# A gated linear attention block with an RWKV feed-forward: late weight blocks, weight loads, first iteration and last turn in another order, and each tile's turn behind all seven products

## What was changed

Blocks 34 and 35 of the weights are staged in the attention stage (turns 9 and 10 take three instead of two), so the middle loop's turn 0 has none. In the attention stage ScalarE's high half of the first block moves behind the gate, VectorE's low half behind the scores. In the middle loop TensorE does all seven products of the projection before it turns the next tile; the last tile L is turned one turn of the loop earlier, inside receptance L - 2. The second late block of a turn moves on ScalarE behind `r_previous`, on VectorE behind the moments, on GpSimd behind `operand_low`. In turn 0 the mix of tile 1 goes behind the moments of tile 2, and the first product of projection 3 is copied there. The fetches of wr, wk2 and wv2 are issued by SyncE, no longer by ScalarE, and at the start of the last loop the copy of the first product stands ahead of `k_previous(2)`.

```diff
         if p == 2:
             return [], [0, 1]
-        if p <= 8:
+        if p <= 10:
             u = 2 + 3 * (p - 3)
             return [u], [u + 1, u + 2]
-        return [], [20 + 2 * (p - 9), 21 + 2 * (p - 9)]
+        return [], [26 + 2 * (p - 11), 27 + 2 * (p - 11)]
 
     def stage_before_pair(p):
...
     def late_stages(q):
 
-        return [34 + 2 * q, 35 + 2 * q] if q < L - 1 else []
+        return [34 + 2 * q, 35 + 2 * q] if 0 < q < L - 1 else []
 
     def made_early(q):
...
         def turn_chunk(q, j):
             for g in range(2):
-                out, freed = take("ln2T", q, j, g, at=(0 if q == 1 else 4) + 2 * j + g)
+                out, freed = take("ln2T", q, j, g, at=(0 if q in (1, L) else 4) + 2 * j + g)
                 t.wait_ge(*done("lnd", q, j))
                 t.wait_ge(*done(*freed))
...
 
         for q in range(nt):
-            first = 5 if q < 2 else 4
+            first = 7
             if q + 2 < nt:
                 products("o", q + 2, o_h, o_l, SEVEN[:first])
-            if q < L:
+            if q < L - 1:
                 turn_chunk(q + 1, 0)
                 turn_chunk(q + 1, 1)
...
                 products("o", q + 2, o_h, o_l, SEVEN[first:])
             if q > 0:
-                products("r", q, xr_h, xr_l, SEVEN)
+                products("r", q, xr_h, xr_l, SEVEN[:5])
+            if q == L - 2:
+                turn_chunk(L, 0)
+                turn_chunk(L, 1)
+            if q > 0:
+                products("r", q, xr_h, xr_l, SEVEN[5:])
         products_feat("k2", 1, xk_h, xk_l, SEVEN)
         products_feat("k2", 2, xk_h, xk_l, SEVEN)
...
             s.activation(out=st_h[:], in_=st_f[:, 0:7, :], func=AF.Copy,
                          scale=WSC).then_inc(*mark("stage_h", u))
-
-        def fetch_halved(nm, part):
-
-            last = {"wo": 15, "wr": 31, "wk2": 47, "wv2": 63}[nm]
-            dst, scr = (S_h, wh_scr) if part == "high" else (S_l, wl_scr)
-            for k in range(7):
-                s.wait_ge(*done("stage_out", last))
-                m = s.dma_start(out=dst[nm][:, k], in_=scr[nm][:, k * 2048:(k + 1) * 2048].rearrange(
-                    "p (c n) -> p c n", c=4))
-                if part == "high":
-                    m.then_inc(*mark(f"{PLACE[nm]}_in{k}", nm, part, by=16))
-                else:
-                    m.then_inc(*mark(f"{PLACE[nm]}_in{k}", nm, by=16))
 
         def ln_apply(p, j):
...
             put_k(p, 2)
             put_k(p, 4)
+            put_k(p, 6)
+            gate(p)
             for u in head:
                 stage_high(u, None)
-            put_k(p, 6)
-            gate(p)
             gla_scores(p - 1, 0)
             put_q(p, 0)
...
         residual(0, 1)
         put_v(L, 1, 1)
-        fetch_halved("wr", "high")
         gla_out(L, 0)
         o_high(1, "a")
...
         first_product("o", 1, ("c12", "o", 0))
         normal(0, 1)
-        s.wait_ge(*done("lnd", 0, 1))
-        fetch_halved("wr", "")
         o_high(2, "a")
         gla_out(L, 1)
...
                     r_high(q, "a")
                 r_high(q, "b")
-                if q + 2 < nt:
-                    first_product("o", q + 2, ("c21", "r", q - 1) if q > 1 else ("c21", "o", 2))
+                if q == L - 1:
+                    r_previous(L)
+                if 1 < q < L - 1:
+                    first_product("o", q + 2, ("c21", "r", q - 1))
             if q + 3 < nt:
                 o_high(q + 3, "a")
-            for u in late_stages(q)[1:]:
-                stage_high(u, None)
-            if q < L:
+            if q < L - 1:
                 turn_chunk(q + 1, 0)
                 turn_chunk(q + 1, 1)
                 r_previous(q + 1)
+            for u in late_stages(q)[1:]:
+                stage_high(u, None)
             if q + 3 < nt:
                 o_high(q + 3, "b")
-            if q == L - 2:
-                s.wait_ge(*done("o_mm", L, 4))
-                fetch_halved("wk2", "high")
-                fetch_halved("wk2", "")
+            if q == 0:
+                first_product("o", 3, ("c21", "o", 2))
             if q > 0:
                 first_product("r", q, ("c21", "o", q + 2) if q + 2 < nt else ("c21", "r", q - 1))
...
             if q + 2 < nt:
                 normal(q + 2, 1)
+            if q == L - 2:
+                turn_chunk(L, 0)
+                turn_chunk(L, 1)
             if q > 0:
                 receptance(q, 0, 1)
                 receptance(q, 1, 0)
 
-        s.wait_ge(*done("r_mm", L, 4))
-        fetch_halved("wv2", "high")
-        fetch_halved("wv2", "")
+        first_product("k2", 1, ("c21", "r", L))
         k_previous(2)
-        first_product("k2", 1, ("c21", "r", L))
         k_high(2, "a")
         for q in range(nt):
...
             ln_stats(p + 1, 0)
             ln_stats(p + 1, 1)
+            gla_scores(p - 1, 0)
             for u in head:
                 stage_low(u)
-            gla_scores(p - 1, 0)
             if p == 2:
                 gla_rms(0, 1)
...
 
         for q in range(nt):
-            if q < L:
+            if q < L - 1:
                 carry(q + 1)
             for u in late_stages(q)[:1]:
...
             if q + 2 < nt:
                 corner22("o", q + 2)
-            for u in late_stages(q)[1:]:
-                stage_low(u)
-            if q < L:
+            if 0 < q < L:
                 mix("r", q + 1, ru, ln2T, mur)
             if q + 2 < nt:
...
                 out_moments(q + 2, 0)
                 out_moments(q + 2, 1)
+            if q == 0:
+                mix("r", 1, ru, ln2T, mur)
+            for u in late_stages(q)[1:]:
+                stage_low(u)
+            if q + 2 < nt:
                 shift(0, "o", q + 2, 0)
                 shift(1, "o", q + 2, 1)
...
             if q < L and made_early(q + 1):
                 operand_low("r", q + 1, "a", xr_l, ru, xr_h)
+            if q == L - 2:
+                carry(L)
             if q > 0:
                 corner12("r", q)
...
         norm_root(2, "2", 1, 0)
         norm_root(3, "2", 1, 1)
-        stage_sum(34)
         for q in range(nt):
             if q + 3 < nt:
                 o_sums(q + 3)
+            if q + 3 < nt:
+                operand_low("o", q + 3, "a", o_l, ou, o_h)
             for u in late_stages(q)[1:]:
                 stage_sum(u)
-            if q + 3 < nt:
-                operand_low("o", q + 3, "a", o_l, ou, o_h)
             if q == 0:
                 operand_low("o", 3, "b", o_l, ou, o_h)
-            if q < L:
+            if 0 < q < L:
                 mixed_sums("r", q + 1, ru)
             if q + 2 < nt:
                 norm_root(0, "o", q + 2, 0)
                 norm_root(1, "o", q + 2, 1)
+            if q == 0:
+                mixed_sums("r", 1, ru)
             if 0 < q < nt - 3:
                 operand_low("o", q + 3, "b", o_l, ou, o_h)
...
             store_o(p - 1)
             stage_store(behind[1])
-            if p < 8:
+            if p < 10:
                 stage_load(behind[1] + 1, None)
 
...
         y.wait_ge(*done("o_lo", 2, "b"))
         load_o(3)
+        fetch_halved("wr", "high")
         store_x2(1)
-
-        stage_load(34, None)
+        y.wait_ge(*done("lnd", 0, 1))
+        fetch_halved("wr", "")
+
+        stage_load(36, None)
         for q in range(nt):
             if q > 1:
                 store_r(q - 1, 2)
                 store_r(q - 1, 3)
-            if q > 0 and q + 2 < nt:
+            if q == L - 1:
+                fetch_halved("wk2", "")
+                load_ln(1)
+            if 0 < q < L - 1:
                 y.wait_ge(*done("lnd", q, 1))
                 y.wait_ge(*done(f"x2_out{q % 2}", q))
...
                 stage_store(u)
                 stage_load(u + 1, None)
-            if q < L:
+            if q < L - 1:
                 store_ln(q + 1)
-            if q == L - 1:
-                load_ln(1)
             for u in late_stages(q)[1:]:
                 stage_store(u)
...
                 load_o(q + 4)
             if q == L - 1:
+                load_x2_again(1)
+            if q == L:
                 load_ln(2)
-                load_x2_again(1)
             if q > 0:
                 store_r(q, 0)
...
             if q + 2 < nt:
                 store_x2(q + 2)
+            if q == L - 2:
+                store_ln(L)
+                y.wait_ge(*done("o_mm", L, 4))
+                fetch_halved("wk2", "high")
         load_x2_again(2)
         store_r(L, 2)
+        y.wait_ge(*done("r_mm", L, 4))
+        fetch_halved("wv2", "high")
+        fetch_halved("wv2", "")
         store_r(L, 3)
 
...
```

## The program it belongs to

```python
def layer(x):                                     # x: (2, 16384, 1024) float32
    x = x + layernorm(attn(layernorm(x)))
    return x + layernorm(ffn(layernorm(x)))

def attn(x):                                      # 8 heads of 128
    q, f, v = silu(x @ Wq.T), sigmoid(x @ Wk.T), x @ Wv.T
    log_f, k = log_sigmoid(f), 1.0 - f
    # S = exp(log_f)[..., None] * S + k[..., None] * v[None, :];  o = q @ S, token by token
    return rmsnorm(gla_scan(q, k, v, log_f)) * norm_w @ Wo.T

def ffn(x):
    x_prev = shift_by_one_token(x)
    xr = mu_r * x + (1.0 - mu_r) * x_prev
    xk = mu_k * x + (1.0 - mu_k) * x_prev
    r = sigmoid(xr @ W_r.T)
    return r * (square(relu(xk @ W_k.T)) @ W_v.T)
```

## The kernel as it stood

| | before |
|---|---|
| time, median of 3 | 2705.18 us |
| time of the profiled execution | 2701.77 us |
| its span, slowest of 8 cores | 2699.9 us |
| TensorE busy | 2490.3 us (92%) |
| VectorE busy | 1400.6 us (52%) |
| ScalarE busy | 1343.7 us (50%) |
| GpSimd busy | 1136.9 us (42%) |
| TensorE busy in 1282 to 1350 us | 55.8 of 68 us, granted clock 0.93 |
| TensorE busy in 1350 to 1400 us | 24.2 of 50 us, granted clock 0.72 |
| TensorE busy in 1700 to 1750 us (one of the steady stretches) | 45.1 of 50 us, granted clock 0.97 |
| TensorE busy in 2000 to 2050 us | 39.4 of 50 us, granted clock 0.87 |
| TensorE busy in 2050 to 2100 us | 32.6 of 50 us, granted clock 0.85 |

### Profiler output for the unedited kernel

The page is one execution under the profiler, slowest core; times in us unless marked ns, Lnnn a source line. Parts: engine busy times, 40 slices in busy tenths (PEclk is TensorE's granted clock), DMA queues, the critical chain, the costliest instruction groups (busy, mean ns, idle before and its releaser), DMA issues.

```text
span 2699.9 us, 56981 instructions; the slowest of 8 cores (2692.0 to 2699.9 us)
## 1 busy us (share of the span) xinstructions
PE 2490.3 (92%) x21117; PEld 1722.6 (64%) x21256; DVE 1400.6 (52%) x2231; ACT 1343.7 (50%) x1763; POOL 1136.9 (42%) x964
## 2 busy tenths in 40 slices
PE   7999999999999999999858898989877899999996
PEld 7677877767887777777424343434334777777773
DVE  6534443344444334343466666666643566667664
ACT  6655554554555555466344444545442545444442
POOL 0422333323333333334565555555512655555541
PEclk9999999999999999999979999999988999999998
DMA  7023323333322233325645464545477144433333
GB/s 234 20 78 71 84 55 89 85 96 70 83 68 66 72 85 85 78 70 164 212 116 173 130 169 134 164 138 161 130 226 213 60 126 126 126 110 98 109 95 94
DMA packets 310272, 308.05 MB, mean 114 GB/s; under 512 B 183152, under 2 KB 248944, under 8 KB 307952
## 3 DMA queue, kind: packets, MB, share of 16 engines
q1 hardware_dynamic: 303952, 282.39, 37.9%
q10 hardware_dynamic: 6048, 22.02, 2.6%
HBM read 161.23 MB, written 128.45 MB: 107 GB/s over the span
## 4 chain that ended last, share of the span: by engine, by line
PE 50%; ACT 9%; issue 9%; DMA 9%; POOL 9%; DVE 8%; SPq 4%; ACTq 1%; DVEq 0%; another core or an unknown queue 0%; POOLq 0%
PE ps L525 16%; PE ps L373 12%; PE ps L541 10%; PE ps L362 6%; DMA ln_scr<-lnp 3%; PE ps L386 2%; POOL st_f L1701 2%; DVE st L1236 2%; DMA st_f<-woT 2%; POOL ebk L1670 2%; DVE ru L1397 1%; DMA st_f<-wv2T 1%; ACT ru L962 1%; POOL kt_l L1672 1%; SPq L1875 1%
## 5 line engine op out<-in xcount | busy, mean ns | idle before, releaser
L541 PE MATMUL ps<-xk_h,wk_h 128*128 128x128 f16 x1792 | 306.5, 221 | 18.8 <-ACT u L889 11.4
L373 PE MATMUL ps<-lnh,wq 128*128 128x256 bf16 x1920 | 316.3, 273 | 4.6 <-ACT kf L770 4.6
L373 PE MATMUL ps<-lnh,wk 128*128 128x256 bf16 x1920 | 315.2, 273 | 0.0
L362 PE MATMUL ps<-wv,lnh 128*128 128x512 bf16 x1023 | 306.9, 379 | 2.5
L541 PE MATMUL ps<-xk_h,wk_l 128*128 128x128 f16 x1792 | 306.5, 221 | 0.0
L541 PE MATMUL ps<-xk_l,wk_h 128*128 128x128 f16 x1792 | 306.4, 221 | 0.0
L373 PE MATMUL ps<-lnl,wk 128*128 128x256 bf16 x960 | 261.7, 273 | 0.0
L373 PE MATMUL ps<-lnl,wq 128*128 128x256 bf16 x960 | 261.7, 273 | 0.0
L525 PE MATMUL ps<-wr_h,xr_h 128*128 128x512 bf16 x446 | 181.6, 407 | 72.2 <-DVE u L1344 58.7
L1281 DVE TENSOR_TENSOR vt_l<-ps,vt_h 128x512 bf16<-128x512 f32 x66 | 44.8, 690 | 369.5 <-ACT vt_h L789 369.5
L1232 DVE SCALAR_TENSOR_TENSOR st_l<-st_f,st_h 128x896 f16<-128x896 f32 x64 | 110.1, 1721 | 194.7 <-ACT st_h L719 192.6
(11 more groups left out here) (185 smaller groups left out, 6613.6 us busy)
## 6 DMA issues: line engine op xcount, KB each, us to landing
ou<-o_scr SPq DMA_DIRECT2D x33, 512.0 KB, 4.8
ln<-ln_scr SPq DMA_DIRECT2D x16, 1028.0 KB, 11.8
xt<-xN SPq DMA_DIRECT2D x16, 1024.0 KB, 6.4
o_scr<-os SPq DMA_DIRECT2D x16, 1024.0 KB, 5.3
x<-xN SPq DMA_DIRECT2D x16, 1024.0 KB, 7.6
x_scr<-x SPq DMA_DIRECT2D x16, 1024.0 KB, 4.8
r_scr<-rf SPq DMA_DIRECT2D x64, 256.0 KB, 3.9
x<-x_scr SPq DMA_DIRECT2D x16, 1024.0 KB, 7.7
```

Source lines behind the costliest of these rows:

```text
L362: m = t.matmul(out[:], xo[:, ci, js], wo[:, ci, half(h)], start=ci == 0 and n == 0, stop=ci == NCH - 1 and n == 2)
L373: m = t.matmul(out[:, os], wo[:, ci, ds], xo[:, ci, ts], start=k == 0 and ci == 0 and n == 0, stop=k == 1 and ci == NCH - 1 and n == 2)
L541: m = t.matmul(out[:, fs], wo[:, SLOT[i], c, fs], xo[:, SLOT[i], cs], start=f == 0 and c == 0 and n == 0 and opens(q, i), stop=f == 3 and ...
```

## Expected

TensorE was taken to bound the kernel, busy for 2490 of 2700 us, with only its idle time to win. Terms: 2705 + 30 - 18 - 21 + 2 = 2698 us; forecast 2696 us, range 2662 to 2728.

## On the chip

Run time went up by 2.1%.

| | before | changed |
|---|---|---|
| times of the fast runs | 2704.88 and 2705.18 us | 2751.87, 2762.55 and 2771.94 us |
| ratio to before, of their means | 1 | 1.0211, 95% interval 1.0123 to 1.0299 |
| spans of cores 0 to 3 in the profiled execution | 2693.3 to 2698.2 us | 2743.7 to 2752.3 us |

The change made the kernel 2.1% slower, where 0.3% faster was forecast. The interval leaves no doubt that it is slower, but not that it is so by more than 2%.

A forecast was written before the change was run, and what follows sets the result against it.

The forecast's parts named there:

- The steady turn: Middle loop, 13 turns: later mix and fourth sum lengthen the sixth receptance product's wait, +23 to +44 us, likeliest +30.
- the way to the other side: Strongest counter-case, middle loop: delayed sigmoids and longer slow clock after stops lose 5 us a turn, 65 in all, giving 2733 us.
- The end of the loop: End of the middle loop: last tile's turn taken out of the way of the sigmoids, some -10 us.
- Two more blocks beside the attention: Attention loop: two more weight blocks staged there may cost 2 us.
- The first turn: Middle loop's first turn: 19.7 us wait for the first product's copy mostly goes, fourth sum still hangs on receptance operands; -18 us.
- The last loop: Before the last loop: first product's copy no longer stands behind ScalarE's issue of 14 weight transfers, -11.4 us.

## Review

### Why the prediction was wrong

The main cause of the measured loss is the later place of the tile's turn. With the tile turned behind all seven products of the projection, a steady turn of the middle loop takes 47.9 us instead of 44.3 on core 1, 42.7 us in 12 turns out of 54.1 us in all. Doing only this to the kernel before made it 1.8% slower (47.6 us a turn); undoing only this in the changed kernel took it from 2762 to 2621 us, 2.6% below the kernel before (38.5 us a turn).

The forecast was 2696 us (its own sum gave 2698), in a range of 2662 to 2728. That loss was in it, as +30 us, but smaller, and gains were set against it that didn't come. Core 1 ended some 61 us above the sum: the end of the middle loop was missed by 29 us, the steady turns by 13, the attention stage by 10, the first turn by 7 and the last loop by 2.

- **The steady turn: right mechanism, term too small.** The forecast was that VectorE's mix starts later, that the fourth sum stands in order behind it, and that the wait ahead of the sixth receptance product grows from 4.5 to 6.3 us, or 7.9 with the block not hidden; +23 to +44 us, likeliest +30. The wait is 7.5 to 7.9 us. With the block in its old place it is 6.7 to 7.1 us, and the path from the mix's start to the sum's end is 15.0 us, as in the forecast; with the block ahead of the shifts it is 15.8 us. GpSimd's root beside the block took 1.39 us, the same operation in the kernel before 0.55, and that is the whole of the 0.8 us: the block's own 1.38 us on VectorE fill a stand of 1.3 us that was there. The forecast also had no term for the clock; it named it only in the way to the other side, with 5 us a turn for delayed sigmoids and slow clock together, where 3.6 us came in all. Behind the longer stops matmuls run at 1.2 GHz for longer: TensorE's busy time for the same 12 turns rose from 477.4 to 482.9 us, granted clock 0.95 and 0.93. With the turn alone moved it rose even to 489.6 (0.90), though the stops there are shorter (6.7 to 7.1 us); why is not shown. The Trainium skill, page "TensorE: Matmul & The Clock Gate", Part 1, says that TensorE's clock drops to half after idling and comes back after sustained work; the trace agrees, with 0.58 to 0.59 us for the first matmul after each of these stops and 0.38 us before them.
- **The end of the loop: the step that failed.** The forecast took 10 us off here, for the last tile's turn taken out of the way of the sigmoids, on top of what the copy ahead of the last loop gives. The stretch from the 13th steady wait to the first product of the last loop grew by 19.3 us instead, from 108.5 to 127.8. The 10 us come from no measured wait: on core 1 the turn's stops for sigmoids were 5.0 us before (3.5 and 1.5). The larger stop there, 9.6 us for the copy of receptance 14's first product, stood behind ScalarE's issue of 14 fetches of wk2; the forecast didn't name it, and it did go. What came in its place is more. First, the turn of tile L now stands inside receptance 14, but the tile is normalised in that same turn, behind the residual and so behind the fourth sum: TensorE waits 13.3 us for it, where a late turn left in its place has 7.55 us for the fourth sum. The forecast saw the sigmoids that the turn had waited for, and didn't ask when its input is made. Second, the fetch of wk2 now runs during receptance 15, with SyncE's stores and loads behind it: the load that ScalarE needs lands 25.3 us after its issue, ScalarE stands 16.9 us, and TensorE 13.4 us for the bank that a sigmoid of ScalarE's, next in its order, has to free. Each put right alone gave 6.6 and 9.5 us (the turn's place; the load ahead of the fetch), and in both a stop of some 12 us for the sigmoid stayed; with both the turn and ScalarE's earlier fetch restored the stretch was 106.9 us.
- **Two more blocks beside the attention: +12 us where +2 was forecast.** The kernel's own turns showed the price. Core 1, before: a turn with three blocks, then two turns with two (window, its length, busy times of TensorE, weight loads, VectorE, ScalarE and GpSimd, clock, DMA share, GB/s).

```profile
559.85:641.30 81.45, 75.55 (x687) 59.17 (x686) 31.57 (x53) 42.35 (x56) 28.60 (x27) 0.98 0.33 79
641.30:714.98 73.68, 69.16 (x631) 53.77 (x630) 29.07 (x49) 42.25 (x54) 26.89 (x24) 0.98 0.35 84
714.98:790.23 75.25, 75.25 (x704) 59.41 (x702) 30.54 (x52) 40.67 (x53) 26.89 (x25) 1.00 0.30 76
```

After, the same last two turns, now with three:

```profile
639.00:718.30 79.30, 74.94 (x695) 58.46 (x693) 31.53 (x53) 41.45 (x54) 28.66 (x27) 1.00 0.33 82
718.30:799.72 81.42, 76.03 (x690) 59.60 (x688) 31.53 (x53) 41.38 (x54) 28.67 (x28) 0.98 0.33 80
```

  The third block costs 6 us a turn (5.6 and 6.2), and the turn behind them is 3.0 us longer. TensorE's waits in the two turns, for the scores' low halves and for the sigmoid of k, grew from 4.6 to 9.8 us; the rest of the 11.8 us is in no wait that the profile shows. That it comes from the block and not from the other reordering in these turns is argued from the turns' lengths: the three turns ahead of them, which have three blocks in both kernels, take 245.5 us before and 246.3 us after. No run separates the two.
- **The first turn: -10.8 us where -18 was forecast, and not from where it was forecast.** The forecast was that the 19.7 us wait for the copy of the first product goes mostly. That wait went, but a wait of 20.2 us for the fourth sum took its place one product later. The gain came from waits that the forecast didn't name: those for ScalarE's squares at the end of the attention stage fell from 9.5 to 0.5 us, and one of 2.6 us for a sum went. In the kernel before, ScalarE issued the 14 fetches of wr just there, but no run puts these alone back, so that they are the reason is argued. That the sign came out right is luck in part. The forecast saw that the fourth sum hangs on the receptance's operands. It missed a transfer: the carried column waits until the tile's store has landed, and SyncE issues that store behind 14 fetches of wr. Core 1, changed kernel:

```profile
1350.78 8.95 SPq L1893 DMA_DIRECT2D wr_l<-wr_l_scr  x7
1359.82 5.05 SPq L1870 DMA_DIRECT2D st_f<-wk2T  x2
1365.02 3.63 SPq L1956 DMA_DIRECT2D ln_scr<-ln2T  x1
...
1389.35 0.17 DVE L1380 COPY ln2T<-ln2T 128x8 f32<-128x8 f32 x1 [10.86 <-DMA ln_scr<-ln2T]
```

- **The last loop: right.** The copy of the first product no longer stands behind the issue of 14 transfers: -11.4 us forecast, from core 6; on core 1 that wait was 10.6 us and is gone, and the last loop is 9.4 us shorter.
- **What the forecast overlooked as a whole.** It priced the later turn against the kernel before, and so didn't see that the change's other half was worth much more. Moving only the second block, behind ScalarE's part of the mix, behind VectorE's moments and behind GpSimd's low half, makes the kernel before 3.0% faster, 38.4 us a turn. What it cost in its old place was a stand: ScalarE stood for 6.9 us for the block's data, for most of which the turned tile was ready, and the mix, the fourth sum and TensorE waited behind it. With the turn late the block's move gives nothing (47.6 and 47.9 us a turn without and with it). Against the kernel with only the block moved, the late turn costs 9.5 us a turn.

On where transfers are issued, the Trainium skill, page "Trainium Kernel Development and Optimization", Key Constraints, says that the issuing queues share the same 16 DMA engines, so that issuing from several saves only issue time. The trace shows such issue time on SyncE (8.8 us for seven fetches of wk2's low half, 16.4 us with the load put ahead of them). With the last tile's turn and ScalarE's fetch of wk2 both put back the end of the loop won 20.9 us; how much of this comes from the issue time and how much from the fetch's start 43 us earlier isn't separated.

### What to carry to other kernels

In a loop that alternates two products, work of the one tile that stands in order ahead of another tile's sum has to be fed while TensorE still has products to do. Here the transposes belong ahead of the projection's last three products: that costs TensorE the same 1.9 us, and VectorE stands 3.4 us ahead of the mix instead of 13.2. Before a step is moved earlier, look up in its own turn when its input is made; and when transfers move to another queue, look at what stands behind them there. Where a change has two halves in one loop, price each with the other absent: one can be worth 3% and the other hide all of it.

### What the hardware showed that was not expected

- A stop lengthens the work behind it. On core 1 the later turn alone costs 27.5 us in waits and 12.2 us more in matmuls at the lower clock, in 12 turns; with the stops gone, by the block's new order alone, the same 2209 records take 459.3 us instead of 477.4.
- The clock doesn't follow the length of the last stop alone. In the kernel before, core 1, the first matmul after a stop of 4.35 us took 0.38 us, after stops of 3.71 and 3.93 us 0.59 us:

```profile
1867.22 0.59 PE L525 MATMUL ps<-wr_h,xr_h 128*128 128x512 bf16 x1 [3.71 <-DVE u L1344]
1911.93 0.59 PE L525 MATMUL ps<-wr_h,xr_h 128*128 128x512 bf16 x1 [3.93 <-DVE u L1344]
1956.89 0.38 PE L525 MATMUL ps<-wr_h,xr_h 128*128 128x512 bf16 x1 [4.35 <-DVE u L1344]
```

- A load of 1 MB took 25.3 us to land behind the fetch of wk2's low half (DMA share 0.96 meanwhile), and 22.3 us when issued ahead of it, with the high half still under way (0.98). The next such load landed after 6.5 us in the one kernel (0.68) and after 6.4 us in the other (0.74).
- GpSimd's root of one column takes longer beside VectorE's work for a weight block. In each of the 12 steady turns of the changed kernel, core 1, the root begun 0.4 us behind the block took 1.39 to 1.46 us; the others, and all in the kernel before, where no block stood beside them, took 0.54 to 0.56 us.
